# Decoder of two layers on one core: the last layer's gates as three products of split operands, its sums in memory begun from the rows, and its last normalisation from moments

**Profile.** How to read it: one execution, slowest core, us unless ns; L and a number is a source line. 1 busy time by engine, 2 the same in 40 slices (tenths; PEclk the granted TensorE clock), 3 DMA queues, 4 the chain that set the end, 5 groups by cost and what they waited for, 6 DMA issues and landing times. The chain is left out here.

```text
span 2425.8 us, 30728 instructions
## 1 busy us (share of the span) xinstructions
PE 2173.4 (90%) x10558; PEld 1116.9 (46%) x10559; DVE 1327.1 (55%) x3170; ACT 767.5 (32%) x1295; POOL 694.2 (29%) x1021
## 2 busy tenths in 40 slices
PE   9999979889999999889999975679888888799993
PEld 5787748654444444344444432323333333344541
DVE  5867768765122117366767665854656564422224
ACT  5554624420122211244343432523232322002223
POOL 1200015446222320333333442111112121215552
PEclk9999989999999999989999987789999999999997
DMA  7211232270377752643343313200000000065554
GB/s 263 73 35 53 87 126 82 86 282 2 123 233 234 243 168 98 165 98 85 80 86 79 80 34 103 81 1 2 1 19 1 19 27 19 18 213 84 90 85 152
DMA packets 101639, 231.30 MB, mean 95 GB/s; under 512 B 18854, under 2 KB 42582, under 8 KB 94334
## 3 DMA queue, kind: packets, MB, share of 16 engines
q1 hardware_dynamic: 78942, 187.64, 24.8%
q0 software_dynamic: 22560, 41.87, 8.1%
HBM read 170.49 MB, written 63.53 MB: 96 GB/s over the span
## 5 line engine op out<-in xcount | busy, mean ns | idle before, releaser
L2081 DVE CUSTOM_DVE_ANT_0 D_ps<-D_ps,D_mask 128x256 f32<-128x256 f32 (+1 forms) x512 | 186.6, 418 | 70.4 <-PE D_ps L1978 69.3
L1830 POOL TENSOR_SCALAR_AFFINE_SELECT D_probs<-D_probs 128x256 f32<-128x256 f32 x256 | 106.1, 420 | 287.9 <-ACT D_probs L1888 287.6
L1888 ACT ACTIVATE D_probs<-D_ps 128x512 f32<-128x512 f32 (+1 forms) x256 | 125.3, 543 | 164.5 <-PE D_ps L2000 164.4
L3081 DVE TENSOR_REDUCE F_neg_max<-F_ps 128x4 f32<-128x2048 f32 (+1 forms) x64 | 93.9, 1488 | 107.7 <-PE F_ps L2979 101.6
L3523 PE MATMUL G_ps<-G_gate_up,G_xgT 128*128 x304 | 138.6, 599 | 0.3 <-DVE G_xgT L3614 0.3
L2831 ACT ACTIVATE F_probs<-F_ps 128x1536 f32<-128x1536 f32 (+1 forms) x48 | 76.3, 1591 | 187.2 <-PE F_ps L2995 187.2
L1391 PE MATMUL C_ps<-C_down_shared,C_hs 128*128 128x512 f32 x256 | 115.4, 600 | 2.5 <-DVE C_hs L1558 2.5
L1379 PE MATMUL C_ps<-C_xT,C_gate_shared 128*128 128x512 f32 x256 | 115.4, 593 | 0.7 <-DMA C_up_shared<-moe_sh_up_dram 0.7
L1379 PE MATMUL C_ps<-C_xT,C_up_shared 128*128 128x512 f32 x256 | 115.1, 592 | 0.0
L1978 PE MATMUL D_ps<-D_k_stack,D_q_stack 96*128 96x256 bf16 (+1 forms) x512 | 93.7, 269 | 9.0 <-DVE D_maxima L2081 7.2
L1228 POOL DMA_INDIRECT expert_sums<-C_y,C_of_slot x32 | 50.4, 1576 | 173.2 <-ACT C_y L1295 104.6
(11 more groups left out here) (551 smaller groups left out, 4732.6 us busy)
## 6 DMA issues: line engine op xcount, KB each, us to landing
C_ring<-moe_experts_dram SPq DMA_DIRECT2D x32, 1536.0 KB, 7.2
qk_parts<-D_parts SPq DMA_DIRECT2D x32, 384.0 KB, 2.5
expert_sums<-A_zeros SPq DMA_DIRECT2D x1, 8192.0 KB, 27.8
C_ring<-expert_sums SPq DMA_DIRECT2D x5, 1536.0 KB, 10.4
D_q_stack<-qk_parts SPq DMA_DIRECT2D x16, 384.0 KB, 4.9
D_k_stack<-qk_parts SPq DMA_DIRECT2D x16, 384.0 KB, 7.9
B_w<-ctxT_dram SPq DMA_DIRECT2D x1, 4096.0 KB, 16.2
B_c<-ctx_dram SPq DMA_DIRECT2D x4, 1024.0 KB, 7.1
```

The costliest lines, as they stand in the source:

```text
L1830: last = nc.gpsimd.affine_select(now[:, :, 0:P], now[:, :, 0:P], [[0, 2], [1, P]], ALU.is_ge, 0.0, base=0, channel_multiplier=-1)
L1888: nc.scalar.activation(probs[at % 2][:, 2 * pair:2 * pair + 2, 0:w], ps[:, 4 + unit % 3, :].rearrange("p (h q) -> p h q", h=2)[:, :, 0:w], ...
L2081: last = nc.vector.tensor_tensor_reduce(now, now, mask[:, first:256], 1.0, -3e38, ALU.add, ALU.max, maxima[n % 2][:, head, t:t + 1])
L3081: last = nc.vector.tensor_reduce(neg_max[n % 2][:, :, t], ps[:, 0:GROUP, at:at + w], AX_X, ALU.max, negate=True)
```

**Timings so far.**

| what | value |
|---|---|
| device time, median of 3 runs | 2431.16 us (2419.25 to 2431.24) |
| the profiled execution's own time | 2427.59 us |
| its span | 2425.8 us |
| TensorE busy over the span | 2173.4 us (90%), granted clock 0.955 |
| last stage, from its first product to the end of the span | 2112.06 to 2425.8 us |
| first product of the loop over tiles | 2161.02 us |
| first and last scatter of the loop | 2175.91 and 2387.88 us |
| from a scatter's issue to its landing, minimum, median, maximum of 38 | 2.7, 4.8, 5.0 us |
| GpSimd's wait ahead of the copy that precedes a scatter, of that ended by the landing of the scatter before | 43.0 us in 22 of 38 |
| idle time of GpSimd ahead of the same copy in the stretch from 2180 us, of that ended by ScalarE's `G_y` | 33.9 us |
| cast of 128x3200 to fp32r on ScalarE, and subtraction of 128x3200 on VectorE (first layer) | 2.86 us, 3.49 us |

**Reference program.**

```python
def expert_ffn(x, wg, wu, wd):
    h = jax.nn.silu(x @ wg) * (x @ wu) / SCALING          # SCALING = 8, wg and wu are 512 x 256, wd is 256 x 512
    return h @ wd

def moe(x, sh_gate, sh_up, sh_down, r_gate, r_up, r_down, router_w, router_b):
    shared = expert_ffn(x, sh_gate, sh_up, sh_down)
    probs = jax.nn.sigmoid(x @ router_w + router_b)
    scores, idx = jax.lax.top_k(probs, 2)                 # 2 of 7 experts
    scores = scores / jnp.sum(scores, axis=-1, keepdims=True)
    w = jnp.sum(jax.nn.one_hot(idx, 7, dtype=x.dtype) * scores[..., None], axis=-2)
    combined = jnp.zeros_like(x)
    for e in range(7):
        combined = combined + w[..., e:e + 1] * expert_ffn(x, r_gate[e], r_up[e], r_down[e])
    return shared + combined

h = x + attention(rmsnorm(x, ln1_w), ...)
out = h + moe(rmsnorm(h, ln2_w), ...)
x = _layernorm(x + out)
```

**Modification.** In the loop over tiles the float32 product with gate and up becomes three products, high by high, high by low and low by high. ScalarE makes the high part of each turned tile and VectorE the low part, which is written over the tile; the seven experts' gate and up weights are split once, ScalarE and VectorE doing so between the operations of the shared expert, and the weights are loaded from the start of the stage on, two experts in flight. The float32 matrix multiplications of the down product and the turns stay. The fill of `choice_sums` with zeros in the stage ahead goes; instead the finished rows `acc` are stored to `choice_sums` in three pieces while the shared expert ends, and the first scatter waits for those. The end no longer adds `acc` nor takes squares on ScalarE: VectorE takes the moments of every row by its own statistics. `hT` is laid out by blocks of 512 tokens.

```diff
-        hT = sb("hT", [P, KD, TOKENS])
...
+        hT, spare = sb("hT", [P, B, KD, S]), sb("spare", [P, 2 * KD * S])
...
-        sp.wait_ge(fill_ready, 2)
+        sp.wait_ge(fill_ready, 1)
         sp.dma_start(table.rearrange("(p t) o -> p (t o)", p=P), fill).then_inc(filled, 16)
-        sp.dma_start(sums.rearrange("(p n) d -> p n d", p=P), zeros.unsqueeze(1).to_broadcast([P, TILES, D])).then_inc(filled, 16)
         for i in range(FIRST, LAST + 1):
...
+    th, gu = ([sb(f"{n}{m}", [P, S]) for m in (0, 1)] for n in ("th", "gu"))
+    gate_up_hi = nc.alloc_sbuf_tensor_at("G_gate_up_hi", [P, R, KD, 2 * F_LAT], F32R, offset=high_place).ap()
...
+    gate_up_lo = nc.alloc_sbuf_tensor_at("G_gate_up_lo", [P, R, KD, 2 * F_LAT], F32R, offset=place).ap()
+
+    ORDER = (0, 1, 2, 5, 3, 4, 6)
+    FRONT = (1, 2, 3, 3, 4, 6, 7)
...
+        down_kept = sb("down_kept", [P, MF, D])
+        place = next_place(nc)
         hid = [sb(f"hid{j}", [P, MF, S]) for j in (0, 1)]
+        x_hi = [nc.alloc_sbuf_tensor_at(f"G_x_hi{j}", [P, KD, P], F32R, offset=place + j * 4 * KD * P).ap() for j in (0, 1)]
...
-            sp.wait_ge(gathered_who, 16)
-            for e in range(R + 1):
-                if e < R:
-                    sp.dma_start(gate_up[:, e, :, 0:F_LAT], d["lat_gate"][e].rearrange("(k p) f -> p k f", p=P)).then_inc(w_in[e], 16)
-                    sp.dma_start(gate_up[:, e, :, F_LAT:2 * F_LAT],
-                                 d["lat_up"][e].rearrange("(k p) f -> p k f", p=P)).then_inc(w_in[e], 16)
-                    sp.dma_start(w_down[:, e, :, :], d["lat_down"][e].rearrange("(k p) f -> p k f", p=P)).then_inc(w_in[e], 16)
-                if e:
-
-                    sp.wait_ge(w_in[e - 1], 16 * 3)
-                    sp.sem_inc(w_ready, 1)
+            for z, e in enumerate(ORDER):
+                if z >= 2:
+                    sp.wait_ge(w_in[ORDER[z - 2]], 16 * 3)
+                sp.dma_start(gate_up[:, e, :, 0:F_LAT], d["lat_gate"][e].rearrange("(k p) f -> p k f", p=P)).then_inc(w_in[e], 16)
+                sp.dma_start(gate_up[:, e, :, F_LAT:2 * F_LAT],
+                             d["lat_up"][e].rearrange("(k p) f -> p k f", p=P)).then_inc(w_in[e], 16)
+                sp.dma_start(w_down[:, e, :, :], d["lat_down"][e].rearrange("(k p) f -> p k f", p=P)).then_inc(w_in[e], 16)
+
+            for first, after in ((0, 2 * GROUP), (2 * GROUP, 3 * GROUP), (3 * GROUP, 4 * GROUP)):
+                if first:
+                    sp.wait_ge(added, after - 2 * GROUP)
+                sp.dma_start(sums[first * P:after * P, :].rearrange("(t p) n -> p t n", p=P), acc[:, first:after, :]).then_inc(kept, 16)
...
+                if j == 0:
+                    pool.wait_ge(kept, 16 * 3)
                 add_rows(0, j)
...
+            def high_of_weights(z):
+                e = ORDER[z]
+                act.wait_ge(w_in[e], 16 * 3)
+                if 2 <= e <= 4:
+
+                    act.wait_ge(gated, MF if e == 2 else 2 * MF)
+                if e == 6:
+
+                    act.wait_ge(hid_ready, 2 * MF)
+                nc.scalar.copy(gate_up_hi[:, e], gate_up[:, e]).then_inc(high_ready, 1)
+
+            nc.scalar.copy(down_kept[:], shared_down).then_inc(down_in_place, 1)
             for u in (0, 1):
                 for m in range(MF):
+                    high_of_weights(u * MF + m)
...
+                    high_of_weights(u * MF + m)
...
+            for z in range(2 * MF, R):
+                high_of_weights(z)
+
+            def high_x(i, c):
+                a = c % 2
+                act.wait_ge(xT_ready[a], done(i, c))
+                nc.scalar.copy(x_hi[a], xgT[a][:]).then_inc(x_hi_ready[a], 1)
...
+                if not last:
+                    high_x(i, c + 1)
...
-                act.wait_ge(mean_ready, t // 2 + 1)
-                if t:
-                    act.wait_ge(squared, t // 2)
-                nc.scalar.activation(junk, row_of_tile(t), ACT.Square, bias=minus_mean[:, t:t + 1],
-                                     accum_out=squares[:, t:t + 1]).then_inc(squared, 1)
-                if t >= 4:
-                    normalise(t - 4)
-            normalise(TILES - 4)
-            normalise(TILES - 2)
+                normalise(t)
...
-                pe.wait_ge(xT_ready[a], done(i, c))
+                pe.wait_ge(x_hi_ready[a], done(i, c))
 
                 pe.wait_ge(tile_hid_ready[a], done_before(i, c))
                 pe.wait_ge(w_ready, e + 1)
+
                 for k in range(KD):
-                    last = nc.tensor.matmul(ps[:, 2 + a, :], xgT[a][:, k, :], gate_up[:, bass.ds(e, 1), k, :],
-                                            start=(k == 0), stop=(k == KD - 1))
+                    nc.tensor.matmul(ps[:, 2 + a, :], x_hi[a][:, k, :], gate_up_hi[:, bass.ds(e, 1), k, :], start=(k == 0), stop=False)
+                for k in range(KD):
+                    nc.tensor.matmul(ps[:, 2 + a, :], x_hi[a][:, k, :], gate_up_lo[:, bass.ds(e, 1), k, :], start=False, stop=False)
+                pe.wait_ge(x_lo_ready[a], done(i, c))
+                for k in range(KD):
+                    last = nc.tensor.matmul(ps[:, 2 + a, :], x_lo[a][:, k, :], gate_up_hi[:, bass.ds(e, 1), k, :],
+                                            start=False, stop=(k == KD - 1))
                 last.then_inc(product1[a], 1)
...
+            def low_of_weights(z):
+                e = ORDER[z]
+                dve.wait_ge(high_ready, z + 1)
+                last = nc.vector.tensor_tensor(gate_up_lo[:, e], gate_up[:, e], gate_up_hi[:, e].bitcast(F32), ALU.subtract)
+                counted = FRONT[z] - (FRONT[z - 1] if z else 0)
+                if counted:
+                    last.then_inc(w_ready, counted)
+
...
+                    low_of_weights(u * MF + m)
...
+                    if t % 2 == 0 and 2 * MF + 2 * u + t // 2 < R:
+                        low_of_weights(2 * MF + 2 * u + t // 2)
...
+            def low_x(i, c):
+                a = c % 2
+                dve.wait_ge(x_hi_ready[a], done(i, c))
+                nc.vector.tensor_tensor(x_lo[a], xgT[a][:], x_hi[a].bitcast(F32), ALU.subtract).then_inc(x_lo_ready[a], 1)
+
             def step(i, c, first, last):
                 a = c % 2
                 if not last:
                     keep_xT(i, c + 1)
+                    low_x(i, c + 1)
                 dve.wait_ge(tile_th_ready[a], done(i, c))
...
-                row = row_of_tile(t)
+
+            def statistics(t):
                 for j, (first, after) in enumerate(LOADS_G):
                     if t == first:
                         dve.wait_ge(loaded[j], 16)
-                steps.after(nc.vector.scalar_tensor_tensor(out=row, in0=row, scalar=1.0, in1=acc[:, t, :], op0=ALU.mult, op1=ALU.add,
-                                                           accum_out=total[:, t:t + 1]))
-                nc.vector.tensor_scalar(minus_mean[:, t:t + 1], total[:, t:t + 1], -1.0 / D, None, ALU.mult).then_inc(mean_ready, 1)
-                row = row_of_tile(t + 1)
-                steps.after(nc.vector.tensor_tensor(row, row, acc[:, t + 1, :], ALU.add))
-                steps.after(nc.vector.bn_stats(stats[:], row))
-                steps.after(nc.vector.bn_aggr(mv[:], stats[:]))
-                nc.vector.tensor_scalar(minus_mean[:, t + 1:t + 2], mv[:, 0:1], -1.0, None, ALU.mult)
-                nc.vector.tensor_scalar(variance[:, t + 1:t + 2], mv[:, 1:2], EPS, None, ALU.add).then_inc(var_ready, 1)
-                dve.wait_ge(squared, t // 2 + 1)
-                nc.vector.tensor_scalar(variance[:, t:t + 1], squares[:, t:t + 1], 1.0 / D, EPS, ALU.mult, ALU.add).then_inc(var_ready, 1)
+                for n in (t, t + 1):
+                    nc.vector.bn_stats(stats[:, n, :], row_of_tile(n)).then_inc(stats_ready, 1)
+
+            def moments(t):
+                for n in (t, t + 1):
+                    dve.wait_ge(stats_ready, n + 1)
+                    nc.vector.bn_aggr(mv[:, n, :], stats[:, n, :]).then_inc(mv_ready, 1)
+
+            def variances(t):
+                dve.wait_ge(mv_ready, t + 2)
+                nc.vector.tensor_scalar(variance[:, t:t + 2], mv[:, t:t + 2, 1], EPS, None, ALU.add).then_inc(var_ready, 2)
 
             def shifts(t):
                 dve.wait_ge(rstd_ready, t // 2 + 1)
-                nc.vector.tensor_tensor(shift[:, t:t + 2], minus_mean[:, t:t + 2], rstd[:, t:t + 2], ALU.mult).then_inc(shift_ready, 2)
-
-            for t in range(0, TILES, 2):
-                add_up(t)
-                if t >= 2:
-                    shifts(t - 2)
-            shifts(TILES - 2)
+                nc.vector.scalar_tensor_tensor(out=shift[:, t:t + 2], in0=mv[:, t:t + 2, 0], scalar=-1.0, in1=rstd[:, t:t + 2],
+                                               op0=ALU.mult, op1=ALU.mult).then_inc(shift_ready, 2)
+
+            for t in range(0, TILES + 4, 2):
+                if t < TILES:
+                    statistics(t)
+                if 2 <= t < TILES + 2:
```

(58 more changed lines are left out.)

11 lines of the change are left out of this document (5 added, 6 removed).

**Predicted.** The prediction took the loop to be bound by scatters that may not overlap, almost abreast of TensorE. Its terms, 3 + 2 + 5 - 2 = 8 us gained and 1 us more for earlier weights, gave 2422 us, range 2409 to 2432.

**Effect.** New time over old: 0.9973, so close to no change.

The changed kernel takes 2418.93 us (median of 20 runs, 2414.2 to 2427.38), the kernel before 2425.46 us in runs taken beside them (median of 20, 2419.25 to 2432.37). The ratio is 0.9973, with a 95% interval of 0.9963 to 0.9983: 6.5 us faster. The profiled execution's own time is 2417.38 us, its span 2415.6 us.

The account below looks back on a forecast made before the run.

Parts of the forecast that it names:

- The scatters hold the loop: Loop over tiles: non-overlapping scatters set the pace at 5.6 to 5.8 us, so little of TensorE's 25 us saving reaches the end.
- Its two parts: Loop gain: 0.1 us for each of 34 tiles, 3 us, plus 2 us behind the loop's last gathers.
- The cost of the split products: Loop, TensorE: twelve split products take 2.79 us against 3.44 us in float32, saving 0.65 us a tile.
- The end: Kernel's end, VectorE: a pair of tiles falls from 2.66 us to 2.05 us, saving 5 us over 8 pairs.
- The front: Ahead of the loop: splitting seven experts' weights, mostly under the shared expert's products, loses 2 us; earlier weights gain 1 us.
- The strongest way to the other side: Shared expert: splits ahead of three additions hold TensorE about 2 us each, late weights, lower clock, loop gives nothing: 2438 us.

**Why the prediction was right, and where a step of it missed.**

The main cause of the measured 6.5 us is the new end. It saves 6.6 us from the first load of the sums to the end of the span (35.1 to 28.5 us). In the kernel before with only the zero fill gone, the sums begun from the stored rows and the new end, it saves 6.8 us there, and the time falls by 5.1 us (1.2 to 9.0 us). The loop gained 5.6 us, and the shared expert ahead of it lost 7.3 us, so the split gates together bring nothing. With 2422 us forecast in a range of 2409 to 2432 us and 2418.93 us measured, the forecast held, but not by its terms alone. It took 9 us off 2431.16 us, a median of three runs; the median of 20 taken beside the changed kernel is 2425.46 us, 5.7 us lower, and the gain was 6.5 us. That a starting point too high and a forecast gain too large met is luck, and so is that errors within the gain cancelled in part: the front lost 6.3 us more than was counted for it, the end gained 1.6 us more and the loop 0.6 us more.

**The scatters hold the loop: right.** The prediction said that the loop's scatters, each waiting for the one before it to land, ran abreast of TensorE at 5.6 to 5.9 us a tile, and that TensorE's gain would mostly vanish behind them. Up to the 35th of 38 tiles a tile takes 5.82 us before and 5.72 us after: 0.1 us lay between TensorE's pace and that of the scatters. In the chain of work that ended last the scatters hold 1.6% before the change and 52.6% after it. With 8 of the 12 split products left out the loop took 206.6 us against 206.4 us. With the odd tiles' scatters sent to a second buffer, so that two could be in flight, the changed kernel's loop took 189.1 us and the kernel's ratio was 0.9915, while the same edit in the kernel before left its loop at 211.8 us, against 212.0 us. So the split is worth about 23 us in the loop where scatters may overlap (211.8 to 189.1 us), close to the 25 us that the prediction had for TensorE's share alone, and 5.6 us where they may not. Its two parts were 3 us along the loop and 2 us behind the last gathers; the traces show 3.5 us up to the scatter of the 35th tile (197.9 to 194.5 us) and 2.1 us behind it (14.1 to 11.9 us).

That the wait may not simply go is a matter of the sums: two tiles can hold the same token. The Trainium skill gives the rule in "DMA: Bandwidth & Descriptors", under "Rules for kernel authors": an accumulating DMA reads its destination and writes it later, another's write to the same bytes in between is lost, and the earlier one's semaphore has to be waited for. No run here shows such a loss.

**The cost of the split products: right.** Twelve split products a tile were forecast at 2.79 us, three times the 0.93 us that four take in the first layer; the trace shows 2.89 us, against 3.44 us for the float32 ones.

**The end: right in kind, too small.** The prediction took 2.05 us for a pair of tiles on VectorE, where it was 2.66 us, and 5 us of gain in all. A pair takes 1.60 us, and the gain is 6.6 us, though VectorE now waits 1.45 us for one of the loads of the sums.

**The front: the step that failed.** The prediction put the splitting of the seven experts' weights at 2 us lost, "mostly under the shared expert's products", and 1 us gained by earlier weights. The measured loss is 7.3 us up to the first turn and 7.1 us up to the first scatter, with no gain from the early loads to be seen. The amount of work was right: seven casts of 1.90 us and seven subtractions of 2.29 us. The place was not: in each engine's order four splits stand in front of the shared expert's tangents and hidden features, and three subtractions in front of its additions, and TensorE waits behind them. Ahead of the turn of the table of choices TensorE idles 5.3 us instead of 2.4 us, ahead of the second half of the gates 0.7 us more, and from that turn on the additions come late, so that this part takes 18.3 us (2143.15 to 2161.49 us) instead of 15.0 us. Part of these waits is not even the split's own time, but that of the load it needs: the second expert's load, asked for from the start of the stage on beside the writes of the table, had landed 16.7 us after its first request, where the kernel before, which asked for it behind those writes, took 9.7 us. What made it slower was not tested by itself. With the subtractions moved to where VectorE is free, and the casts behind the hyperbolic tangents, the front took 47.7 us to the first turn (47.3 us before the change) and 64.0 us to the first scatter (63.9 us), and the kernel's ratio was 0.9956. So the loss was one of place. Moving each split only behind the work of its own step gave back 0.7 us, because the fourth then stood ahead of the copies of the table.

**The strongest way to the other side was half there.** It had splits ahead of three additions at 2 us each, late weights, and the loop giving nothing, 2438 us. The delay came, at about 3.3 us in the additions and 3.6 us in two waits ahead of them, but loop and end gave 12.2 us against it.

**What to carry to other kernels.**

Before making the busiest engine cheaper, find the chain that runs abreast of it, here a scatter that must land before the next starts: of GpSimd's 38 waits the landing ended 22 and the tile that comes from TensorE 15, two limits within 0.1 us a tile, and the gain ended at the second. A long wait there did not yet mean a limit: freeing it in the kernel before brought nothing. Work that is put "under" another engine's products costs here by its place in its own engine's order and by the load it waits for: the same seven splits cost 7.1 us up to the first scatter in one order and 0.1 us in another. Put such work behind the last operation that anyone waits for, and look at what comes next in that queue too. A tail that is paced by one engine's small operations (2.66 us for a pair of tiles, two of the passes over the rows being additions) deserves the same look: here it gave 6.6 us, more than the loop's 5.6 us.

**What the runs showed of the hardware.**

- An accumulating scatter of 128 rows of 2 KB takes a median of 4.8 us from issue to landing, with one in flight and with two (15 and 15 of them at 4.8 us between 2200 and 2350 us with two buffers), while the last ones of the loop landed in 2.7 us. Those last ones carry nothing: from 2384.5 to 2390.5 us, with two of them, the DMA moved 0.00 MB, so 2.7 us is the price of an empty scatter here. The Trainium skill's fit in "DMA: Bandwidth & Descriptors", under "Anatomy of one DMA — SWDGE (gpsimd) path", is about 2.0 us and the bytes over 436 GB/s, from which my estimate for 256 KB is 2.6 us; the full accumulating scatters of this trace take nearly twice that, and the measurement decides.
- TensorE's granted clock in the loop was 1.00 (its 2.4 GHz level) at 94% and at 100% busy, and a mean of 0.90 at 70% busy, when two thirds of the gate products were left out and TensorE waited 0.2 to 2.9 us a tile for the gathered rows. There the down product became slower as well, 2.04 us instead of 1.88 us in the tile shown. In the timeline of that kernel four products take 1.18 us, and 2.05 us in the next tile, behind a wait of 2.31 us:

```profile
2300.28 1.18 PE L3558 MATMUL G_ps<-G_gate_up_hi,G_x_hi 128*128 x4
2301.30 1.88 PE L3569 MATMUL G_ps<-G_w_down,G_hidT 128*128 x4
...
2305.49 1.11 PE L3535 MATMUL G_ps<-ident,G_xg 128*128 128x128 f32 x4 [2.31 <-DMA G_xg<-normed,G_row_now]
...
2306.68 2.05 PE L3558 MATMUL G_ps<-G_gate_up_hi,G_x_hi 128*128 x4
2308.54 2.04 PE L3569 MATMUL G_ps<-G_w_down,G_hidT 128*128 x4
```

- Small scatters land later beside loads of weights: eight writes of the table of choices took a median of 4.0 us to land before the change and 9.9 us after it, when the loads start with the stage instead of behind the table. Beside one 2 MB store of the rows, with the loads left behind the table, they took 6.6 us.
